# Rotary rotation of one query tile on GpSimd instead of VectorE, and a later slot for one tanh

**Profile.** How to read it: one execution, slowest core, us unless ns; L and a number is a source line. 1 busy time by engine, 2 the same in 40 slices (tenths; PEclk the granted TensorE clock), 3 DMA queues, 4 the chain that set the end, 5 groups by cost and what they waited for, 6 DMA issues and landing times.

```text
span 319.8 us, 13883 instructions; the slowest of 8 cores (314.6 to 319.8 us)
## 1 busy us (share of the span) xinstructions
PE 301.6 (94%) x6063; PEld 180.3 (56%) x6063; DVE 238.4 (75%) x438; ACT 191.8 (60%) x435; POOL 133.9 (42%) x206
## 2 busy tenths in 40 slices
PE   6799888899999999999999999999999999999993
PEld 5766334575656766555647455556555555644560
DVE  4668876747898758988997877869999999910245
ACT  2114024745567648656685764766878787898940
POOL 5301959345667786435542033124122121312443
PEclk9999999999999999999999999999999999999999
DMA  7984595933213320740302003003020100000003
GB/s 167 313 277 119 123 172 127 225 85 76 53 38 101 102 79 4 198 105 4 86 4 53 4 3 121 4 3 119 5 54 2 45 15 7 2 4 2 2 3 132
DMA packets 17507, 24.29 MB, mean 76 GB/s; under 512 B 5294, under 2 KB 11302, under 8 KB 17318
## 3 DMA queue, kind: packets, MB, share of 16 engines
q1 hardware_dynamic: 16486, 22.22, 26.9%
q10 hardware_dynamic: 960, 1.18, 1.2%
HBM read 17.16 MB, written 6.03 MB: 73 GB/s over the span
## 4 chain that ended last, share of the span: by engine, by line
PE 76%; DVE 9%; DMA 6%; issue 2%; ACT 2%; SPq 1%; POOL 1%; DVEq 0%; ACTq 0%
PE st L927 19%; PE o_ps L960 17%; PE pp L769 17%; PE pp L876 14%; DVE mp L991 6%; PE pp L775 2%; PE pp L816 2%; DMA bias_bc<-bias 2%; DMA w_qk<-wqk 2%; PE pp L885 2%; ACT probs L1221 2%; DMA k_parts<-parts 2%; DVE y_f L1071 1%; PE pp L904 1%; SPq L629 1%
## 5 line engine op out<-in xcount | busy, mean ns | idle before, releaser
L1221 ACT ACTIVATE probs<-st 128x512 f32<-128x512 f32 (+3 forms) x384 | 168.1, 492 | 71.7 <-PE st L927 69.4
L991 DVE TENSOR_REDUCE mp<-pp 128x1 f32<-128x512 f32 (+10 forms) x297 | 172.0, 624 | 37.1 <-PE pp L885 25.0
L927 PE MATMUL st<-q_stack,k_stack 99*32 99x512 bf16 (+15 forms) x1536 | 131.6, 312 | 1.0 <-ACT probs L1221 0.8
L876 PE MATMUL pp<-k_stack,q_stack 96*32 96x512 bf16 (+15 forms) x1432 | 113.9, 312 | 1.9 <-DVE mp L991 1.4
L1306 POOL TENSOR_SCALAR_AFFINE_SELECT probs<-probs 128x512 f32<-128x512 f32 x64 | 40.6, 634 | 102.4 <-ACT probs L1221 102.4
L960 PE MATMUL o_ps<-probs,v_ones 128*32 128x512 f32 (+3 forms) x704 | 78.3, 483 | 1.4 <-issue 1.4
L927 PEld LDWEIGHTS st<-q_stack,k_stack 99*32 99x32 bf16 x1536 | 56.5, 96 | 38.1 <-ACT probs L1221 15.4
L876 PEld LDWEIGHTS pp<-k_stack,q_stack 96*32 96x32 bf16 x1432 | 51.1, 95 | 39.9 <-issue 18.0
L885 PE MATMUL pp<-k_stack,q_stack 128*32 128x32 bf16 (+1 forms) x980 | 48.1, 186 | 0.7 <-issue 0.5
L885 PEld LDWEIGHTS pp<-k_stack,q_stack 128*32 128x32 bf16 x980 | 33.6, 97 | 14.9 <-issue 10.7
L769 PE MATMUL pp<-w_f,xn_T 128*32 128x512 f32 x256 | 33.5, 594 | 1.4 <-DVE y_f L1071 1.2
(11 more groups left out here) (87 smaller groups left out, 254.4 us busy)
## 6 DMA issues: line engine op xcount, KB each, us to landing
q_stack<-q_parts SPq DMA_DIRECT2D x15, 192.0 KB, 3.6
q_parts<-parts SPq DMA_DIRECT2D x9, 256.0 KB, 4.1
x_t<-x SPq DMA_DIRECT2D x8, 256.0 KB, 7.2
out<-x_t SPq DMA_DIRECT2D x8, 256.0 KB, 2.2
q_stack<-q_parts SPq DMA_DIRECT2D x15, 128.0 KB, 3.4
w_qk<-wqk SPq DMA_DIRECT2D x5, 256.0 KB, 9.6
cos_sin<-rope_q SPq DMA_DIRECT2D x2, 512.0 KB, 7.1
w_f<-wf SPq DMA_DIRECT2D x1, 1024.0 KB, 12.5
```

The costliest lines, as they stand in the source:

```text
L876: mm = nc.tensor.matmul(to[rows, 0:own], q_stack[0:DATA_ROWS, n % QBUF, mine], k_stack[0:DATA_ROWS, first // HALF, g, start:start + own], ...
L927: mm = nc.tensor.matmul(st[rows, unit % ST_BANKS, a[j]:b[j]], k_stack[0:ROWS, kt // HT, s % KV, keys_of_strip(kt, j)], q_stack[0:ROWS, s % ...
L991: nc.vector.tensor_reduce(mp[:, n % 2, 0 if edge else 1, block:block + count], got[:, 0:count * width].rearrange("p (b k) -> p b k", b=cou ...
L1221: nc.scalar.activation(probs[:, z % PBUF, h, 0:n], st[:, unit % ST_BANKS, 0:n], ACT.Exp).then_inc(exp_done, 1)
```

**Starting point.**

| what | value |
|---|---|
| median of 3 runs | 340.26 us (322.58, 340.26, 341.13) |
| profiled execution, its own time | 321.51 us |
| its span, slowest core | 319.8 us |
| TensorE matmul busy | 301.6 us, 94% |
| VectorE busy | 238.4 us, 75% |
| ScalarE busy | 191.8 us, 60% |
| GpSimd busy | 133.9 us, 42% |
| TensorE idle before the maxima's matmuls (L876) until VectorE's reduction | 1.4 us |
| a mask on GpSimd (L1306) | 634 ns, x64 |
| a product of sums and reciprocals on GpSimd (L515), from the timeline | 0.62 us |

**Computes.**

```python
xn = layernorm(x)
q, k, v = xn @ wq, xn @ wk, xn @ wv
q, k = rope(q), rope(k)          # even' = e*cos - o*sin ; odd' = e*sin + o*cos
s = causal_softmax(q k^T / 4) v @ wo
y = xn @ (weight * scale).T + bias
out = x + s * y * sigmoid(y)     # the kernel: (tanh(y/2) + 1) * y, halved later
```

**Change tried.** Tile 4 leaves `TURNS`, the list of tiles that VectorE rotates straight from the PSUM banks (two multiplications on each bank, a subtraction, an addition). ScalarE now copies its two banks (`EVAC`), and GpSimd rotates the copy in three steps (`ROPE`) in slots 9, 10 and 11. The copies `PART` move from slots 10 and 12 to 12 and 13, the subtractions `SPLIT` from slots 11 and 13 to 12 and 13; two of the three stores move with them. The tanh of the last token tile moves from slot 33 to slot 37, its gate from 34 to 38.

```diff
-TURNED_JOBS = [("E", 0, 0), ("O", 0, 0), ("K", 0), ("E", 1, 0), ("O", 1, 0)]
+TURNED_JOBS = [("E", 0, 0), ("O", 0, 0), ("K", 0)]
...
-TURNS = (1, 0, 4)
+TURNS = (1, 0)
+SIDE_TANH = FIRST[KV] + 5
 POOL_GATES = [t for t in range(NT) if t != HT]
 for m in (3, 4, 5):
     r = JOB_END[TILE_JOBS[m][-1]] + 1
-    if m in TURNS:
-        for odd, job in enumerate(TILE_JOBS[m]):
-            DVE_SIDE[JOB_END[job] + 1] += [("TURN", m, step) for step in ((0, 1), (2, 3, 4, 5))[odd]]
-        slots = (r + 1, r + 2, r + 3, r + 4)
-    else:
-        for job in TILE_JOBS[m]:
-            ACT_SIDE[JOB_END[job] + 1].append(("EVAC", job))
-        for step in range(3):
-            POOL_SIDE[r + step].append(("ROPE", m, step))
-        slots = (r + 4, r + 4, r + 6, r + 6)
+    for job in TILE_JOBS[m]:
+        ACT_SIDE[JOB_END[job] + 1].append(("EVAC", job))
+    for step in range(3):
+        POOL_SIDE[r + step].append(("ROPE", m, step))
+    slots = (r + 3, r + 3, r + 4, r + 4) if m == 4 else (r + 4, r + 4, r + 6, r + 6)
     for part in range(2):
         ACT_SIDE[slots[2 * part]].append(("PART", m, part))
         POOL_SIDE[slots[2 * part + 1]].append(("SPLIT", m, part))
...
-    ACT_SIDE[z + 2].append(("TANH", t))
-    (POOL_SIDE if t in POOL_GATES else DVE_SIDE)[z + 3].append(("G", t))
+    at = SIDE_TANH if t == WHOLE else z + 2
+    ACT_SIDE[at].append(("TANH", t))
+    (POOL_SIDE if t in POOL_GATES else DVE_SIDE)[at + 1].append(("G", t))
...
         def roped_count(m):
-            return 4 if m in (1, 4) else 5
+            return 4 if m == 1 else 5
```

**Estimate beforehand.** The prediction took TensorE to bound this stretch. Stall +4.0, freed VectorE -1.0 and tanh -0.5 gave +2.5 us, 0.8%, on the lowest time before, 322.6 us: 325 us, range 320 to 343 us.

**Effect.** Change in run time: +1.4%.

| | before | changed | ratio, 95% interval |
|---|---|---|---|
| first series, median | 322.58 us | 327.79 us | 1.0136 [1.0076, 1.0196] |
| second series, median | 320.96 us | 323.85 us | 1.0090 [1.0060, 1.0120] |
| profiled execution, first series: own time, span | 321.51, 319.8 us | 327.79, 326.0 us | |

The changed kernel is slower, by about 1%.

A forecast was written before the change was run, and what follows sets the result against it.

The forecast's parts named there:

- the main wait: ScalarE's queue, after slot 12's exponentials: ScalarE stands 5 us before tile 4's first bfloat16 copy, waiting for GpSimd's rotation.
- The rotation on GpSimd: GpSimd, behind the fifth step's maxima split (93.2 us): 7.5 us of rotation plus other work, ending at 103.8 us.
- TensorE stalls about 4 us: Fourth score tile of slot 13, reached at about 101.2 us: TensorE, with three score banks, stalls about 4 us.
- Freeing VectorE of 4.1 us of work: Six operations of about 0.69 us leave VectorE, for which TensorE's maxima matmuls waited 1.4 us: gain 1 us.
- The tanh in a shorter slot: Last tanh, 0.64 us, moved from full-width exponentials to a shorter slot: gives back 0.5 us.
- The strongest rival: Last query tile: GpSimd's rotation starts 4 us late, ScalarE and TensorE held up again, 330 us; slower by over 2%: 0.14.
- The sum: Whole kernel: +4.0 - 1.0 - 0.5 is +2.5 us, 0.8%, giving 325 us; within 2% had chance 0.83.

**Why the prediction had the main wait right and its sum too small.**

The main cause of the loss is one wait in ScalarE's queue. The copy of tile 4's rotated values stands in slot 12, ahead of slot 13's exponentials; GpSimd, which now rotates the tile in order among masks and other side work, ends 3.6 us after ScalarE gets there. With three score banks TensorE runs out of room and waits 2.9 us. The stage meant below is the time from ScalarE's copy of the turned row maxima in slot 11 to the same copy in slot 14: 9.5 us before, 13.9 us in the changed kernel, as means of eight cores. With only the copies and subtractions moved one slot later, the rotation still on GpSimd, it fell to 9.6 us and the kernel to 1.0017 [0.9988, 1.0045] of the time before. The changed kernel has 1.0136 [1.0076, 1.0196] and, in a second series, 1.0090 [1.0060, 1.0120]; it was not timed on the chip of that variant.

The prediction's steps:

- **The rotation on GpSimd takes 7.5 us and, with two masks, a split and a product in between, ends about 10.6 us after the split of the maxima.** It took 10.3 us. It began 1 us earlier than reckoned, because VectorE had given the maxima sooner. So ScalarE waited 3.6 us and not 5. The Trainium skill, "GPSIMD Engine Reference", section 4.1, puts two-input elementwise work on GpSimd at about twice VectorE's time; the traces agree, with 1.27 against 0.68 us for 128x512.
- **TensorE stalls about 4 us, in one wait.** That one wait was 2.9 us. The prediction left out a second: in slot 13 ScalarE stood 1.5 us more for GpSimd's subtraction, and where the clock was full TensorE waited 0.5 us again. On those cores the stage took 13.26 us against 9.51, 3.75 us more: the size was right in part by luck, as one wait was reckoned too long and the other was missing.
- **Freeing VectorE of 4.1 us of work gives 1 us.** It gave 0.7 us, the same on every core (slots 9 to 11, 5.75 instead of 6.45 us). Little of that work had held up TensorE.
- **The tanh in a shorter slot gives 0.5 us.** It gave 0.5 us (slots 28 to 36, 20.3 instead of 20.8 us), also when it was moved alone.
- **The strongest rival, a second stall at the last query tile.** It did not come: slots 14 to 20 took 19.0 and 18.6 us against 18.8. It showed only in the variant with the later copies (21.0 us).
- **The sum, +2.5 us or 0.8%.** This is the step that failed. It went by a stall that costs its own length, and had no term for what TensorE does behind it. On five of eight cores in one profile and six in another the granted clock fell from 1.00 to as low as 0.50, that is from 2.4 to 1.2 GHz, after the idle time, and on one of them a chunk of eight matmuls took 1.89 instead of 1.07 us. The stage became 13.8 to 15.1 us on those cores, 0.5 to 1.9 us more than on the cores with full clock. With matmuls of no use put into the wait, the clock stayed full and all eight cores took 13.3 us.

With +3.75 us for the stall, 0.6 us for the clock (the mean over the cores of one run, 13.86 - 13.26), -0.7 and -0.5 us the sum is +3.15 us, 1.0%; from slot 9 to slot 82 the mean over the cores is +3.3 and +3.0 us in two profiles. That agrees with the 0.9% of the second series. Of the clock's 0.5 to 1.9 us per core, 0.9 us shows in the kernel's time (323.85 us, and 323.00 us with the wait filled, on one chip), and there the intervals overlap.

The 1.4% of the first series is not explained in full. It rests on three times of each kernel and is wide. In its profile the cores also came to slot 9 later than before by 1.5 us on average (87.8 against 86.3 us), by 5.8 us on core 2, the slowest; the stretch of 12.9 us up to slot 9 is the same in both kernels, so the delay lies ahead of it, where the change moves nothing. The two slowest cores of that profile, 2 and 6, show a granted clock of 0.75 and 0.72 between 42 and 48 us; no core of the profile before does. Whether that is chance stays open.

The Trainium skill, "TensorE: Matmul & The Clock Gate", section "What's actually happening", says that the array's clock is halved or given in full by how busy TensorE was lately. The traces agree: windows at 0.50 on core 3 in the second profile follow the wait, and the clock fell on no core in that stage once the wait was filled. On two or three cores a wait of the same length left it full.

**What to carry to other kernels.**

Before side work moves to a slower engine, add up that engine's whole queue from the moment the input is there, and put the consumer behind that end, not behind the count of slots: one slot decided here between about 1% lost and 0.2%, which is within the interval. A wait of an in-order engine is paid by its next user as soon as the buffers between them are full: three score banks hid a wait of 1.0 us, all but 0.4 us or less of one of 1.3 us, and not one of 3.6 us. The next buffer can be held up in turn: one slot later for the copies cost 2.1 us in the stage behind. A stall of TensorE that ends can cost more than its length, so read the granted clock in the stretch behind it, core by core.

**What the runs showed of the hardware.**

A single wait of 2.9 us on an otherwise busy TensorE was enough to lower the granted clock on some cores and left it at 1.00 on others that executed the same program (cores 1 and 5 in both profiles of the changed kernel had a stage, from slot 11 to slot 14, of 13.26 to 13.27 us; core 0 had 15.12 in the first, core 3 15.11 in the second). So the cost of one stall differs by up to 1.9 us from core to core. The core that it hit hardest was not the slowest of the kernel in either profile (322.1 us of 326.0, and 319.7 of 321.1), as the cores also differ by several us in when they reach slot 9 (85.6 to 91.0 and 83.8 to 87.5 us).
